# Writing the softmax shift into the stacked query tile: four rows by one VectorE product instead of one row by a DMA transfer

### What does this kernel compute?

```python
def xattn(query, key, value, mask, Wq, Wk, Wv, Wo):
    Q = (query @ Wq).reshape(b, q_len, G, Hpg, dh) / sqrt(dh)
    K = (key @ Wk).reshape(b, kv_len, G, dh)
    V = (value @ Wv).reshape(b, kv_len, G, dh)
    scores = einsum('bqghd,bkgd->bghqk', Q, K)
    rel = arange(kv_len)[None, :] - arange(q_len)[:, None]
    scores = scores + alibi_slopes(16).reshape(1, G, Hpg, 1, 1) * rel
    scores = where(mask[:, None, None, None, :], scores, neg)
    w = softmax(scores)
    out = einsum('bghqk,bkgd->bqghd', w, V)
    return out.reshape(b, q_len, 512) @ Wo

x = x + xattn(layernorm(x), ctx, ctx, mask, Wq, Wk, Wv, Wo)
x = x + ffn(layernorm(x), w_gate, w_up, w_down, ln_weight)
```

### What was edited?

The four negative maxima of a query and group (one for each head) are written by VectorE's maxima into columns 96 to 99 of a zeroed 96 + 4 column tile. Two transposes of 100x100 (one for each group) take the place of one of 100x8, and so bring the maxima of the four heads to partitions 96 to 99, one head on each. One VectorE product (put_shift) multiplies them, repeated over four blocks of 100 columns, by a 4x4 identity mask and writes the result as four rows of q_st: row 96 + h holds the shift in head h's columns and zero elsewhere. k_st has ones in these four rows. ScalarE's copy and the transfer are gone. Since scores_by_query now runs over the same 105 rows (101 before), the four rows are set to zero for each batch by a transfer from a DRAM scratch. scores_by_key runs over 105 rows (102 before). put_shift(b, 0) stands on VectorE after maxima(b, 0, 3), and put_shift(b, 1) after the last split_ctx of the batch.

```diff
--- before.py
+++ after.py
@@ -36,11 +36,10 @@
...
 AUG = 3
-AUG_AT = 96
+SHIFT_AT = 96
+AUG_AT = SHIFT_AT + HPG
 SLOPE_AT = AUG_AT + 2
-SHIFT_AT = AUG_AT + 5
-SQ_ROWS = SHIFT_AT
-ST_ROWS = SHIFT_AT + 1
+ROWS = AUG_AT + 2 + AUG
 QG = 4
@@ -86,6 +85,7 @@
...
     out_tok = out.rearrange("b s d -> (b s) d")
+    zero_d = nc.dram_tensor("zero_scratch", [HPG, GROUPS * HPG * S], F32).ap()
     q_add_s = nc.dram_tensor("q_add_scratch", [H * (2 + AUG), S], F32).ap()
@@ -163,8 +163,8 @@
...
         v_sb = att("v_sb", [P, 3, NT, KV], F32)
-        neg_max = att("neg_max", [P, 2, 2, HPG], F32)
-        shift_sb = att("shift_sb", [P, 2, S], F32R)
+        neg_max = att("neg_max", [P, 2, 2, AUG_AT], F32)
+        shift_pick = att("shift_pick", [P, HPG], F32)
         rden = att("rden", [P, HPG, S], F32)
@@ -241,7 +241,8 @@
...
         block = whole.enter_context(nc.Block())
-        NCONST = 5
+        NCONST = 6
+        PUTS = 1
         LEAD = 5
@@ -279,7 +280,8 @@
...
             for dst, src in ((ident[:], ident_d), (mask_u8, mask), (key_cols[:, 0, :], key_index_d),
-                             (key_cols[:, 1, :], pad_add_d), (q_add[0:S, :], q_add_d.rearrange("q h a -> q (h a)"))):
+                             (key_cols[:, 1, :], pad_add_d), (q_add[0:S, :], q_add_d.rearrange("q h a -> q (h a)")),
+                             (shift_pick[:], shift_pick_d)):
                 sp.dma_start(dst, src).then_inc(s["const_in"], 16)
@@ -296,6 +298,9 @@
...
                 load_x(i)
+            sp.dma_start(zero_d.rearrange("h (k q) -> (h k) q", k=P // 4 // HPG),
+                         ctx_sb[96:P, 0, 2, 0:GROUPS * QCOL // 8]).then_inc(s["zero_out"], 16)
+            sp.wait_ge(s["zero_out"], 16)
             load_ctx(0)
@@ -319,7 +324,7 @@
...
                     for par in range(2):
-                        sp.dma_start(q_st[AUG_AT:SHIFT_AT, par, :, :].rearrange("p g q -> p (g q)").bitcast(F32),
+                        sp.dma_start(q_st[AUG_AT:ROWS, par, :, :].rearrange("p g q -> p (g q)").bitcast(F32),
                                      q_add_s.rearrange("(h a) q -> a h q", h=H)).then_inc(s["q_add_in"], 16)
@@ -337,6 +342,8 @@
...
                                  ).then_inc(s[f"q_in{par}"], 16)
+                sp.dma_start(q_st[SHIFT_AT:AUG_AT, par, :, :].rearrange("p g q -> p (g q)").bitcast(F32),
+                             zero_d).then_inc(s[f"q_in{par}"], 16)
 
@@ -346,7 +353,7 @@
...
                 after(sp, s["st_ready"], exps_before(b - 1, 0, 0))
-                sp.dma_start(k_st[SLOPE_AT:SHIFT_AT, par, :, :].bitcast(F32),
+                sp.dma_start(k_st[SLOPE_AT:ROWS, par, :, :].bitcast(F32),
                              aug_d[b, :, :].unsqueeze(1).broadcast_to([AUG, GROUPS, KP])
@@ -484,7 +491,7 @@
...
                     else:
-                        pe.wait_ge(s["shift_saved"], 2 * (b - 2) + 1)
+                        pe.wait_ge(s["shift_put"], PUTS * (2 * (b - 2) + 1))
                 elif c == 1:
@@ -506,7 +513,7 @@
...
                     pe.wait_ge(s["cl_saved"], DB * b + DB - 1)
-                    after(pe, s["shift_saved"], 2 * (b - 1))
+                    after(pe, s["shift_put"], PUTS * 2 * (b - 1))
                 if c == DB - 1:
@@ -526,15 +533,15 @@
...
                     pe.wait_ge(s[f"k_in{par}"], 16 * K_DMAS * (b // 2 + 1))
-                    pe.wait_ge(s[f"q_in{par}"], 48 * (b // 2 + 1))
+                    pe.wait_ge(s[f"q_in{par}"], 64 * (b // 2 + 1))
                     pe.wait_ge(s["q_add_in"], 32)
...
                 for g in (2 * h, 2 * h + 1):
-                    last = nc.tensor.matmul(score[0:S, g, 0:KP], q_st[0:SQ_ROWS, par, g, r * S:(r + 1) * S],
-                                            k_st[0:SQ_ROWS, par, g, :], start=True, stop=True)
+                    last = nc.tensor.matmul(score[0:S, g, 0:KP], q_st[0:ROWS, par, g, r * S:(r + 1) * S],
+                                            k_st[0:ROWS, par, g, :], start=True, stop=True)
                 last.then_inc(s["sq_ready"], 1)
@@ -543,25 +550,27 @@
...
                     else:
-                        pe.wait_ge(s["shift_saved"], 2 * b)
+                        pe.wait_ge(s["shift_put"], PUTS * 2 * b)
                 else:
...
                     else:
-                        pe.wait_ge(s["shift_saved"], 2 * b + 1)
-                nc.tensor.transpose(work(0)[0:2 * HPG, 0:S], neg_max[0:S, h, :, :].rearrange("p g r -> p (g r)"),
-                                    ident[0:S, 0:S]).then_inc(s["shift_ready"], 1)
+                        pe.wait_ge(s["shift_put"], PUTS * (2 * b + 1))
+                for g in range(2):
+                    last = nc.tensor.transpose(work(0)[0:AUG_AT, g * S:(g + 1) * S], neg_max[0:S, h, g, :],
+                                               ident[0:S, 0:S])
+                last.then_inc(s["shift_ready"], 1)
 
...
                 if t == 0:
-                    pe.wait_ge(s[f"shift_in{h}"], 16 * (b + 1))
+                    pe.wait_ge(s["shift_put"], PUTS * (2 * b + h + 1))
                 else:
...
                     last = nc.tensor.matmul(score[0:TILE_N[t], g, 0:QCOL],
-                                            k_st[0:ST_ROWS, par, g, TILE_AT[t]:TILE_AT[t] + TILE_N[t]],
-                                            q_st[0:ST_ROWS, par, g, :], start=True, stop=True)
+                                            k_st[0:ROWS, par, g, TILE_AT[t]:TILE_AT[t] + TILE_N[t]],
+                                            q_st[0:ROWS, par, g, :], start=True, stop=True)
                 last.then_inc(s["st_ready"], 1)
@@ -861,16 +870,6 @@
...
 
-            def save_shift(b, h):
-                act.wait_ge(s["shift_ready"], 2 * b + h + 1)
-                after(act, s[f"shift_in{h}"], 16 * b)
-                after(act, s["st_ready"], exps_before(b - 2, h, NT))
-                nc.scalar.copy(shift_sb[0:2 * HPG, h, :], work(0)[0:2 * HPG, 0:S]).then_inc(s["shift_saved"], 1)
-                act.wait_ge(s["shift_saved"], 2 * b + h + 1)
-                nc.scalar.dma_start(q_st[SHIFT_AT:ST_ROWS, b % 2, 2 * h:2 * h + 2, :].rearrange("p g q -> p (g q)"
-                                                                                        ).bitcast(F32),
-                                    shift_sb[0:2 * HPG, h, :].bitcast(F32)).then_inc(s[f"shift_in{h}"], 16)
-
             for c in range(DB):
@@ -878,7 +877,7 @@
...
                 save_ctx(1, c)
-            act.wait_ge(s["pool_init"], 4)
+            act.wait_ge(s["pool_init"], 5)
             for b in range(B):
@@ -886,7 +885,6 @@
...
                         exponentials(b - 1, 1, t)
-                save_shift(b, 0)
                 if new:
@@ -902,7 +900,6 @@
...
                 exponentials(b, 0, 2)
-                save_shift(b, 1)
             for t in range(NT):
@@ -1002,14 +999,16 @@
...
             pool.wait_ge(s["q_add_out"], 16)
-            nc.gpsimd.memset(k_st[AUG_AT:P, :, :, :].bitcast(F32), 1.0).then_inc(s["pool_init"], 1)
+            nc.gpsimd.memset(k_st[SHIFT_AT:P, :, :, :].bitcast(F32), 1.0).then_inc(s["pool_init"], 1)
             pool.wait_ge(s["pool_init"], 3)
...
                 pool.wait_ge(s[f"qd_in{par}"], 16 * NG)
+            nc.gpsimd.memset(neg_max[:], 0.0).then_inc(s["pool_init"], 1)
+            pool.wait_ge(s["pool_init"], 4)
             nc.gpsimd.memset(probs[96:P, 2, :], 0.0).then_inc(s["pool_init"], 1)
-            pool.wait_ge(s["pool_init"], 4)
+            pool.wait_ge(s["pool_init"], 5)
 
@@ -1224,8 +1223,17 @@
...
                     after(dve, s["shift_ready"], 2 * (b - 1) + h + 1)
-                nc.vector.tensor_reduce(neg_max[0:S, h, :, r], score[0:S, 2 * h:2 * h + 2, 0:KP], AX_X, ALU.max,
+                nc.vector.tensor_reduce(neg_max[0:S, h, :, SHIFT_AT + r], score[0:S, 2 * h:2 * h + 2, 0:KP], AX_X, ALU.max,
                                         negate=True).then_inc(s["max_done"], 1)
+
+            def put_shift(b, h):
+                dve.wait_ge(s["shift_ready"], 2 * b + h + 1)
+                nc.vector.tensor_tensor(
+                    q_st[SHIFT_AT:AUG_AT, b % 2, 2 * h:2 * h + 2, :].rearrange("p g (h q) -> p g h q", h=HPG),
+                    work(0)[SHIFT_AT:AUG_AT, 0:2 * S].rearrange("p (g q) -> p g q", g=2).unsqueeze(2).broadcast_to(
+                        [HPG, 2, HPG, S]),
+                    shift_pick[SHIFT_AT:AUG_AT, :].unsqueeze(1).unsqueeze(3).broadcast_to([HPG, 2, HPG, S]),
+                    ALU.mult).then_inc(s["shift_put"], 1)
 
@@ -1244,6 +1252,7 @@
...
                 split_ctx(1, c)
+            dve.wait_ge(s["pool_init"], 5)
             for b in range(B):
@@ -1258,6 +1267,7 @@
...
                 maxima(b, 0, 3)
+                put_shift(b, 0)
 
@@ -1275,6 +1285,7 @@
...
                     split_ctx(b + 2, 3)
+                put_shift(b, 1)
             invert(B - 2, 2)
```

(6 more changed lines are left out.)

### What did one profiled run look like?

One profiled execution on the slowest core, in us unless ns is written; L12 is line 12 of the kernel. 1 busy time (PEld: TensorE's weight loads), 2 busy tenths in 40 slices (PEclk: granted clock), 3 DMA queues, 4 the chain that ended last, 5 costly groups with the idle time before them and its releaser, 6 DMA issues.

```text
span 1244.8 us, 17297 instructions
## 1 busy us (share of the span) xinstructions
PE 1061.4 (85%) x5874; PEld 645.4 (52%) x5874; DVE 868.6 (70%) x1565; ACT 603.6 (48%) x1014; POOL 444.3 (36%) x407
## 2 busy tenths in 40 slices
PE   3657996989999999989999986689999999999986
PEld 2447995655665566655665552234444444444432
DVE  4556753677777777767777774288877788777783
ACT  4765542444444444444444542145555455555454
POOL 0003310343444434343444443143333343433431
PEclk9667998899999999999999996699999999999997
DMA  9603666455445554455445542000011110111100
GB/s 320 212 2 106 209 249 174 114 137 148 124 118 132 149 139 120 126 138 144 117 124 137 150 110 77 8 26 19 33 35 34 34 35 18 34 35 34 35 18 17
DMA packets 72959, 124.23 MB, mean 100 GB/s; under 512 B 9064, under 2 KB 43368, under 8 KB 72744
## 3 DMA queue, kind: packets, MB, share of 16 engines
q1 hardware_dynamic: 71848, 122.93, 35.2%
q10 hardware_dynamic: 1024, 0.21, 0.1%
HBM read 91.20 MB, written 31.69 MB: 99 GB/s over the span
## 4 chain that ended last, share of the span: by engine, by line
PE 33%; DVE 26%; issue 15%; DMA 14%; ACT 9%; POOL 4%; SPq 0%; ACTq 0%; DVEq 0%; POOLq 0%
DMA q_st<-shift_sb 10%; PE banks L536 6%; PE banks L562 6%; PE banks L500 5%; DVE h_sb L1345 5%; DVE neg_max L1227 3%; DVE xm_sb L1309 3%; PE banks L573 3%; PE banks L464 3%; ACT probs L861 3%; POOL hw_sb L1052 2%; DVE sc L1353 2%; PE banks L493 2%; DMA x_sb<-in_x_dram 2%; PE banks L583 2%
## 5 line engine op out<-in xcount | busy, mean ns | idle before, releaser
L1227 DVE TENSOR_REDUCE neg_max<-banks 100x2 f32<-100x724 f32 x256 | 233.6, 913 | 126.7 <-PE banks L536 126.5
L1019 POOL TENSOR_TENSOR psum<-probs 128x800 f32<-128x800 f32 x64 | 120.9, 1890 | 333.7 <-ACT probs L861 333.7
L861 ACT ACTIVATE probs<-banks 128x800 f32<-128x800 f32 (+1 forms) x192 | 160.6, 837 | 89.1 <-PE banks L562 89.0
L1052 POOL TENSOR_TENSOR hw_sb<-h_sb,lnw_sb 128x512 f32<-128x512 f32 x100 | 127.2, 1272 | 209.3 <-DVE h_sb L1345 206.2
L536 PE MATMUL banks<-k_st,q_st 101*100 101x362 f32 x512 | 144.6, 364 | 34.0 <-ACT probs L861 24.6
L562 PE MATMUL banks<-q_st,k_st 102*128 102x400 f32 (+1 forms) x384 | 116.4, 385 | 21.4 <-DMA q_st<-shift_sb 18.3
L1023 POOL TENSOR_TENSOR psum<-psum,probs 128x800 f32<-128x800 f32 x64 | 121.5, 1899 | 9.2
L536 PEld LDWEIGHTS banks<-k_st,q_st 101*100 101x100 f32 x512 | 73.0, 170 | 90.3 <-issue 44.4
L692 PE MATMUL banks<-gate_t,xq_t 128*128 128x512 bf16 x400 | 103.7, 382 | 17.5 <-DVE h_sb L1345 15.6
L933 ACT ACTIVATE sq_sb<-h_sb 128x1024 bf16<-128x1024 f32 x50 | 52.9, 1058 | 118.8 <-DVE h_sb L1345 118.8
L1233 DVE RECIPROCAL rden<-banks 128x100 f32<-128x100 f32 x128 | 98.5, 773 | 10.3 <-PE banks L583 10.3
(11 more groups left out here) (137 smaller groups left out, 1911.8 us busy)
## 6 DMA issues: line engine op xcount, KB each, us to landing
q_st<-q_scratch SPq DMA_DIRECT2D x96, 200.0 KB, 3.6
k_st<-k_scratch SPq DMA_DIRECT2D x96, 181.0 KB
ctx_sb<-in_ctx_dram SPq DMA_DIRECT2D x64, 256.0 KB, 5.1
ctx_sb<-in_ctx_dram SPq DMA_DIRECT2D x32, 210.0 KB, 5.5
x_sb<-in_x_dram SPq DMA_DIRECT2D x32, 200.0 KB
q_scratch<-q_hi SPq DMA_DIRECT2D x8, 800.0 KB, 4.6
q_scratch<-q_lo SPq DMA_DIRECT2D x8, 800.0 KB, 6.3
xr_sb<-in_x_dram SPq DMA_DIRECT2D x25, 256.0 KB, 2.9
```

Of the source, the lines that this page charges most:

```text
L861: nc.scalar.activation(probs[0:k, t, 2 * h * QCOL:2 * (h + 1) * QCOL].rearrange("p (g q) -> p g q", g=2), score[0:k, 2 * h:2 * h + 2, 0:QC ...
L1019: nc.gpsimd.tensor_tensor(psum2[0:TILE_N[0], part], probs[0:TILE_N[0], 0, part], probs[0:TILE_N[0], 1, part], ALU.add).then_inc(s["psum_ha ...
L1052: nc.gpsimd.tensor_tensor(hw_sb[:, part], h_sb[:, k % 2, part], lnw_sb[:, part], ALU.mult).then_inc(s["f_hw"], 1)
L1227: nc.vector.tensor_reduce(neg_max[0:S, h, :, r], score[0:S, 2 * h:2 * h + 2, 0:KP], AX_X, ALU.max, negate=True).then_inc(s["max_done"], 1)
```

### How long did it take before?

| what | value |
|---|---|
| median of 3 runs | 1243.63 us (1241.58 to 1246.66) |
| the profiled execution's own time | 1246.6 us |
| its span in the profile | 1244.8 us |
| busy over the span: PE (TensorE matmul) | 1061.4 us, 85% |
| DVE (VectorE) | 868.6 us, 70% |
| ACT (ScalarE) | 603.6 us, 48% |
| POOL (GpSimd) | 444.3 us, 36% |
| attention, 300 to 700 us: PE busy in each 100 us | 89.9 to 91.4 us |
| the same stretch: DVE busy in each 100 us | 73.3 to 74.8 us |
| the transfer q_st<-shift_sb in the chain that ended last | 10% of the span |

### Faster or slower?

Run time went up by 3.8%.

The kernel after takes 1291.91 us (median of 4 runs, 1288.37 to 1292.57) against 1243.80 us of the kernel before (4 runs, 1241.58 to 1246.66): the ratio is 1.038, with a 95% interval of 1.0351 to 1.0408. It is 48 us slower. The profiled execution of the kernel after took 1288.37 us by itself, with a span of 1286.3 us.

What follows compares the result with a forecast made beforehand. It took attention to be bound by whichever wait ends last in each half batch of the engines' fixed interleaving. 24 us added by VectorE's products less 18 us removed gave 6 to 8 us slower, 1251 us, range 1235 to 1266.

Steps and rivals of the forecast that it cites:

- the direction: Whole kernel: slower by 6 to 8 us; chances slower 0.50, same 0.25, faster 0.25.
- the second transpose, the zero rows and the further rows: Attention stage: the second transpose, zero rows and four more contraction rows stay in slack, with nothing added to the time.
- one product at 0.98 us: VectorE in attention: each of 64 added products over 4 partitions x 800 elements takes 0.98 us, 63 us in all.
- the delay that the one ahead of the next batch's first maximum leaves: put_shift(b, 1) on VectorE, with only 0.25 us idle there: about 0.75 us a batch stays, 24 us in 32 batches.
- the removal of the copy and the transfer: Second half of a batch: TensorE's score products no longer wait for the transfer, 18 us saved over the run.
- the earlier copy of v_t: ScalarE's v_t copy, 0.76 us late, moves up; it absorbs the first product's delay but is counted as no further gain.
- the delay of the first product: put_shift(b, 0) falls into VectorE's idle 1.51 us and delays the next half's first maximum by only some 0.3 us.
- The strongest other side: Second half gains 0.7 us instead of 0.4, first half absorbs part of the product: near 1235 us; faster had chance 0.25.

### Why the prediction had the direction right and the size wrong

The forecast was 6 to 8 us slower, 1251 us; the kernel became 48 us slower. The main cause is not in the forecast's sum at all: TensorE's context transpose and key projection wait until VectorE's product has read the transposed maxima, since they reuse its bank of PSUM (the memory that TensorE writes to), and the idle time ahead of the key projection takes TensorE's clock down. With the transposed maxima put into a free score bank, all else as in the change, the kernel took 1241.6 us instead of 1291.9 us: the held bank costs 50 us, more than the whole loss.

The 50 us divide as follows. With three idle products put into the wait for the bank, and every wait kept, the kernel took 1259.2 us: 33 us less, which is nearly all the clock. In the trace after, 18 of 31 first halves of a batch, from one of VectorE's products to the next, are 1.52 us longer than the other 13 (9.55 for 8.03 us), 27 us, and none with the filling. The rest is the waiting as such: the second half of a batch takes 10.28 us with the held bank and 9.74 us without, the first 8.03 and 7.88 us, together 0.69 us, some 21 us in 31 batches.

To set these beside the kernel before, the halves are counted from TensorE's transpose of the maxima, which every kernel has (mean of the 29 batches between the first and the last two, from the starts in the traces):

| kernel | first half, us | second half, us |
|---|---|---|
| before | 7.81 | 9.69 |
| after | 9.65 | 9.60 |
| after, with the free bank | 8.56 | 9.06 |

Point by point:

- The forecast let the second transpose, the zero rows and the further rows stay in slack, and counted VectorE's products only as far as they delay VectorE's own maxima. This is the step that failed. It followed the product to what stands behind it on VectorE, and left out who waits to reuse its source. The diff shows it: in the key projection and the context transpose the wait for shift_saved (a ScalarE copy of 0.21 us, made right after the transpose) becomes one for shift_put (a VectorE product of 1.0 us that, the second time in a batch, stands behind a reciprocal and a split). The 0.96 us of TensorE's idle time are this wait. The drop of the clock behind them could not be read from the stretch of attention before, where the clock was 1.00 from 300 to 700 us.
- The forecast took one product at 0.98 us, and the delay that the one ahead of the next batch's first maximum leaves at 0.75 us, 24 us in all. Right. The product took 997 ns (its two rows give 1.08 ns an element and 0.13 us fixed, not 1.04 and 0.15, and so 0.995 us), and with the free bank the first half is 0.75 us longer than before. A product of that shape with an operand in PSUM, added to the kernel before with nobody waiting for a bank, made the kernel 26 us slower (ratio 1.0205, 1.014 to 1.027), some 5 us of it by three batches at the low clock.
- The forecast priced the removal of the copy and the transfer at 18 us, TensorE's listed idle time ahead of the scores by key. Too small. With the free bank the second half is 0.63 us shorter than before, 18 us in 29 batches, where the listed time is 11 us in the 28 batches from 250 to 740 us, 0.40 us each. The first and the last batches gain apart from that: from the transpose of one batch to that of the next it is 18.5 us at the start and 20.0 us at the end in the kernel before, and 15.1 and 16.4 us with the free bank, 7 us together, about what the listed time has outside that stretch. (Between the runs with the bare product in the kernel before, 1274.0 us, and with the free bank, 1241.6 us, lie 32 us; but the first also holds the three batches at the low clock, and its second halves are 0.18 us longer than those of the kernel before.) Starts tell more than idle time. The context transpose and the scores by key behind it, first with the transfer (the bare product in the kernel before):

```profile
458.81 0.53 PE L494 MATMUL banks<-ident,ctx_sb 128*128 128x128 f32 x3
...
459.66 0.63 PE L564 MATMUL banks<-q_st,k_st 102*128 102x400 f32 x2 [0.32 <-DMA q_st<-shift_sb]
```

  and without it (the change with a free bank):

```profile
443.61 0.53 PE L498 MATMUL banks<-ident,ctx_sb 128*128 128x128 f32 x3
...
443.91 0.61 PE L558 MATMUL banks<-q_st,k_st 105*128 105x400 f32 x2
```

  From start to start it is 0.85 us with the transfer and 0.30 us without: the transfer held TensorE 0.55 us where the idle time says 0.32, since the ends of the pipelined products, from which idle time is counted, are modelled. In the kernel before the same count gives 0.60 us a batch from 250 to 740 us, near the 0.63 us above.
- The forecast had the earlier copy of v_t absorb the delay of the first product. Not in the kernel after, where the held bank took it away: v_t is copied at once (at 440.48 us, 0.06 us behind the start of the product), but the context transpose ahead of the transpose of v waits 0.35 us for the bank. With the free bank it holds: counted from the start of the second half's first score products, the first maximum comes after 0.81 us (0.61 us in the kernel before), and the next one after 2.54 us (2.53 us before), so the delay is gone by then.
- The strongest other side named was an end near 1235 us, if the removal gave 0.7 instead of 0.4 us a batch and the first half took up part of the product. With the free bank the kernel is 0.4% faster than before (ratio 0.9958, 0.9939 to 0.9976), so the change without the held bank lies on that side: the removal gave 0.63 us and the 7 us at the ends, while the first half took up nothing beyond the 0.25 us of idle time already counted. The held bank turns the sign, so that the forecast had the direction right was luck.

In ratios, each the difference of two runs: plus 2.05% for the bare product, plus 4.2% for the held bank (1.038 less 0.9958), and minus 2.5% for what is left, the copy and the transfer above all, which makes the 3.8% measured. The size of the second depends on what stands around it: in the kernel before with the bare product the same two waits added 33 us (1274.0 to 1306.9 us). Not settled is why the clock falls in 18 batches and not in the 13 others, of which 11 have the same 0.94 to 0.96 us of idle time ahead of the key projection, and why the first and the last batches gain as much as they do.

### What carries over to other kernels?

When an operation moves from one engine to another, ask not only who waits for its result and what stands behind it on the new engine, but who waits for its source: a program that reuses a PSUM bank holds it from the write to the end of the last read, so a slow or late reader stops the next writer. A wait that a diff merely renames (here from a copy to a product) is a new wait as long as the new operation and the queue ahead of it, and here a bank that lies idle in just that stretch took it away. To price a removed wait on TensorE, compare starts of its products, not the listed idle time, which was shorter here (0.40 for 0.60 us a batch).

### What did the runs show of the hardware that was not expected?

- The granted clock fell from 1.00 to 0.50 behind a stretch in which TensorE was busy 0.74 of 1.70 us, and stayed there for some 3 us of full work; the products of 362 columns then started every 0.30 us instead of 0.165 us. Idle products in the same gap (0.69 us of them) kept it at 1.00. A gap of 0.82 us inside the key projection, ahead of score products in the run with the free bank (row below), did not bring it down. That the lower level is half of the upper one is what the Trainium skill says too (TensorE: Matmul & The Clock Gate, What's actually happening), and the rows agree with 0.50.

```profile
451.88 0.58 PE L540 MATMUL banks<-k_st,q_st 105*100 105x362 f32 x2 [0.82 <-DVE neg_max L1213]
```

- A VectorE product of 4x800 elements took 997 ns with one operand in PSUM, though GpSimd ran beside 63 of 64 of them, and 987 to 2710 ns with both in SBUF, nearly always ending 0.85 us after the GpSimd add that was under way. The Trainium skill (SBUF — State Buffer, Who interferes with whom) has it that a VectorE instruction with two SBUF inputs contends with a GpSimd one that reads SBUF, and one with a single SBUF input does not; both runs agree.
